# A graph network's last layer stored before its norm, and the norm done on the way to the scatter

## The chip, the cores and the metric

One core of a Trainium2 chip. The time is the device time of one launch in microseconds, the median of three runs. The engines are TensorE (PE; PEld is its weight load), VectorE (DVE), ScalarE (ACT), GpSimd (POOL, which here only issues indirect DMAs) and SyncE (SP, whose queue issues all other loads and stores). Sixteen DMA engines move what they issue.

## The reference

`x` has 100000 nodes of 64 features, and there are 50000 edges sorted by `dst`. Four blocks run one after the other, each followed by a residual and a layer norm; the last is the one that is changed.

```python
def _L3_gnn_ref(in_feat, src, dst, W_pool, b_pool, W_self, W_neigh, bias):
    h = in_feat
    for l in range(3):
        m = jax.nn.relu(h[src] @ W_pool[l] + b_pool[l])
        agg = jax.ops.segment_max(m, dst, num_segments=n)
        agg = jnp.where(jnp.isfinite(agg), agg, 0.0)
        h = h @ W_self[l] + agg @ W_neigh[l] + bias[l]
        if l < 2:
            h = jax.nn.relu(h)
    return h
x = _layernorm(x + _L3_gnn_ref(x, src, dst, ...), axis=-1)
```

A node without incoming edges gets `agg = 0`. All is float32.

## The kernel before

Edges and nodes are cut into 98 groups each. An edge group is 512 edges (`ET` = 4 tiles of 128), a node group 1024 nodes (`NT` = 8). Every table in DRAM has one row for each node, as if it had no incoming edge, and one row for each edge; the row of the last edge of a destination is that node's true value. A program is a list of stages (`PHASES`), one after the other: `l0`, `l1`, `l2a`, `r1`, `r2`, `l2c`, then `l3a`, `l3b`, `l3c` (the three layers above), and `scatter`. In each layer stage both the edge groups and the node groups go through:

- Edges: GpSimd gathers 4 x 128 rows of the table before into `stack` (L712), SyncE loads the edge's own rows (L579) and the segment mask (`side`, L557). TensorE transposes (L815), ScalarE copies out (L1036, L1043), TensorE forms the message (L913), VectorE takes the running maximum with a scan (L1564), TensorE combines (L854) into PSUM.
- Nodes: SyncE loads `nrows` (L590), TensorE transposes (L825) and multiplies (L872).

In `l3a` and `l3b` a relu follows and the rows are stored. In `l3c` the end is longer. Edges: VectorE adds the bias out of PSUM into `res` (L1473) and the residual from T3 (L1479, loaded by L564), ScalarE squares (L1116), VectorE reduces (L1509), ScalarE takes the root (L1138), VectorE inverts (L1529) and scales (L1538), and SyncE stores to the table FA (L601). Nodes: the same with `nres` (L1487, L1501, L1130, L1522, L1146, L1545, L1551) and a store to the output `out_rows` (L605); their T3 rows come by L568. `scatter` then loads each edge group of FA (L611), after all stores of `l3c`, and GpSimd scatters its rows to `out_rows` (L679); rows of edges that aren't the last of their destination have an index out of bounds and are dropped.

The order of work on each engine is fixed by hand. `run_skewed` takes pairs (ahead, step); turn g of an engine's loop does each step in the order listed, for group g + ahead. `lead(p)` holds the numbers. On VectorE in `l3c` a turn is: scan (g+2), reduction of the edges (g), reduction of the nodes (g), bias and residual of the edges (g+1), inverse and scaling of the edges (g), bias and residual of the nodes (g+1), inverse and scaling of the nodes (g). On SyncE it is: own rows (g+5), `side` (g+4), stores of edges and nodes (g), `nrows` (g+5), T3 rows (g+3). SyncE waits in this order and on each step's semaphore; everything behind a waiting step waits too.

Buffers: `stack`, `wide_rows`, `side`, `nrows` and `shared` (the T3 rows) have four of each (`RING`), `res` and `nres` two. So `add_up` and `add_up_nodes` for group g wait until the store of group g-2 has landed:

```python
dve.wait_ge(*s["nout_summed"].after(ph, g))
dve.wait_ge(*nstored.after(ph, gr.back(2)))
last = V.tensor_tensor((nvres if p.hidden else nres)[b][:, :, 0:D], ...)
```

Between stages `barrier` makes SyncE, GpSimd and VectorE wait for all stores of the stage before.

## Time and profile before

| | |
|---|---|
| median of 3 runs | 6517.67 us (6514.2 to 6518.33) |
| profiled execution | 6521.85 us, span of its core 6520.1 us |
| granted TensorE clock, mean | 0.818 of full speed |
| busy: PE, DVE, ACT, POOL | 4487.1, 4188.6, 2384.5, 4679.1 us |
| `l3c`, first gather to first scatter | 5406.4 to 6007.0 us |
| `scatter`, first to last scatter | 6007.0 to 6512.3 us |

Times in the trace are microseconds from the span's start; "mean ns" is nanoseconds. An engine's busy time leaves out register, branch and semaphore instructions and the issuing of DMAs by SyncE. Records of an engine can overlap by a little: the next instruction's start, not the duration, says what one costs. L12 is line 12 of the kernel. "idle <- X" or "A <- X" names what ended a wait.

### The profile page before, as it was taken

How to read it: one execution, taken by the hardware profiler on the slowest of the kernel's cores; microseconds unless marked ns; L12 is line 12 of the kernel's file. 1: busy time of each engine (PE TensorE's matmuls, PEld its weight loads, DVE VectorE, ACT ScalarE, POOL GpSimd, SP SyncE). 2: the span in 40 equal slices, each digit the busy share in tenths (PEclk: the TensorE clock that was granted, in tenths of full speed). 3: DMA queues.
4: the chain of work that ended last, by engine and by line, in shares of the span. 5: the costliest groups of instructions: out<-in, count | busy, mean ns of one | idle time of the engine just before them, and what ended most of it. 6: DMA issues, size and time to landing. Idle time of an engine off the chain costs nothing.

```text
span 6520.1 us, 124499 instructions
## 1 busy us (share of the span) xinstructions
PE 4487.1 (69%) x24961; PEld 3159.8 (48%) x24961; DVE 4188.6 (64%) x11602; ACT 2384.5 (37%) x4915; POOL 4679.1 (72%) x4343
## 2 busy tenths in 40 slices
PE   9802776776888777776988855558888887886000
PEld 7602666665555444444655534444554555664000
DVE  9913998887444788785776659994444447997000
ACT  6501554554444211111221124435555554554000
POOL 6767776776766578776877777757776776665777
PEclk9956887877999888888999975559999998887555
DMA  8994776776777555556876659987776777886111
GB/s 129 132 54 112 211 211 187 207 206 187 216 216 217 116 81 85 78 81 112 157 147 132 132 133 268 266 253 204 210 206 195 211 210 209 246 246 199 46 46 41
DMA packets 1434339, 1075.07 MB, mean 165 GB/s; under 512 B 906210, under 2 KB 1087778, under 8 KB 1434236
## 3 DMA queue, kind: packets, MB, share of 16 engines
q1 hardware_dynamic: 1107820, 931.20, 49.7%
q0 software_dynamic: 225952, 141.24, 17.1%
q10 hardware_dynamic: 100464, 1.61, 2.7%
q14 instruction: 81, 0.66, 0.0%
q8 instruction: 22, 0.36, 0.0%
HBM read 710.83 MB, written 391.04 MB: 169 GB/s over the span
## 4 chain that ended last, share of the span: by engine, by line
POOL 22%; issue 12%; DMA 9%; DVE 7%; PE 2%; SPq 2%; DVEq 1%; POOLq 0%; ACT 0%; ACTq 0%
POOL stack L712 11%; DMA T<-summed,idx_sum 5%; POOL T L698 5%; POOL out_rows L679 4%; DVE nres L1501 2%; DVE key L1564 1%; DMA T<-res 1%; DMA T<-nres 1%; DMA FA<-res 1%; DVE res L1479 1%; DVE nres L1487 1%; POOL T L692 1%; DVE res L1473 1%; DVE nres L1551 1%; DVE nstat_var L1522 1%
## 5 line engine op out<-in xcount | busy, mean ns | idle before, releaser
L815 PE MATMUL bank<-eye,stack 128*128 128x128 f32 x2744 | 518.2, 321 | 936.1 <-DVE idx_src_own L1363 297.0
L1564 DVE TENSOR_TENSOR_SCAN key<-side,key,bank 64x512 f32<-64x512 f32 x686 | 870.5, 1269 | 272.7 <-PE bank L913 251.9
L712 POOL DMA_INDIRECT stack<-G,idx_src_own x784 | 758.2, 967 | 320.8 <-issue 260.0
L712 POOL DMA_INDIRECT stack<-T,idx_src_own x784 | 747.9, 954 | 295.0 <-issue 294.7
L815 PEld LDWEIGHTS bank<-eye,stack 128*128 128x128 f32 x2744 | 356.2, 163 | 1041.4 <-issue 1040.6
L941 PE MATMUL bank<-wide,brows 128*68 128x512 f32 (+5 forms) x1568 | 694.1, 593 | 0.2 <-ACT brows L1086 0.2
L1051 ACT ACTIVATE wide_n<-bank 128x512 f32<-128x512 f32 x686 | 412.0, 601 | 573.3 <-PE bank L825 560.7
L698 POOL DMA_INDIRECT V<-summed,idx_sum x294 | 475.0, 1616 | 194.6 <-issue 128.6
L698 POOL DMA_INDIRECT T<-summed,idx_sum x294 | 467.2, 1589 | 198.4 <-DMA T<-summed,idx_sum 101.7
L1043 ACT ACTIVATE key<-bank 64x512 f32<-64x512 f32 x686 | 406.2, 592 | 309.8 <-PE bank L815 291.7
L662 POOL DMA_INDIRECT wide_rows<-in_x,edge_i x392 | 391.7, 999 | 168.4 <-issue 114.0
L679 POOL DMA_INDIRECT out_rows<-wide_rows,idx_out x392 | 385.4, 983 | 161.4 <-issue 120.9
L712 POOL DMA_INDIRECT got<-T,idx_src_own x392 | 370.5, 945 | 179.7 <-issue 117.1
L712 POOL DMA_INDIRECT got<-V,idx_src_own x392 | 392.2, 1000 | 128.5 <-issue 115.0
L1104 ACT COPY summed<-bank 128x272 f32<-128x272 f32 (+1 forms) x196 | 74.2, 378 | 1075.4 <-DMA V<-summed,idx_sum 615.4
L825 PE MATMUL bank<-eye,nrows 128*128 128x128 f32 x2744 | 461.7, 296 | 0.0
L712 POOL DMA_INDIRECT got<-XH,idx_src x392 | 370.1, 944 | 125.4 <-issue 118.9
L872 PEld LDWEIGHTS bank<-pair_self,wide_n 128*128 128x128 f32 x2352 | 311.7, 207 | 261.4 <-issue 261.4
L941 PEld LDWEIGHTS bank<-wide,brows 128*68 128x68 f32 (+1 forms) x1568 | 233.3, 157 | 393.5 <-issue 381.2
L825 PEld LDWEIGHTS bank<-eye,nrows 128*128 128x128 f32 x2744 | 371.9, 156 | 56.1 <-issue 56.0
L1395 DVE TENSOR_TENSOR_SCAN back<-side,back,bank 64x512 f32<-64x512 f32 x196 | 249.3, 1272 | 219.2 <-PE bank L801 202.7
L872 PE MATMUL bank<-pair_self,wide_n 128*128 128x128 f32 x2352 | 371.4, 305 | 0.0
(279 smaller groups left out, 10393.9 us busy)
## 6 DMA issues: line engine op xcount, KB each, us to landing
side<-same_d SPq DMA_DIRECT2D x784, 128.0 KB
T<-nres SPq DMA_DIRECT2D x294, 256.0 KB
nrows<-T SPq DMA_DIRECT2D x294, 256.0 KB
src_rows<-src_d SPq DMA_DIRECT2D x196, 256.0 KB
shared<-T SPq DMA_DIRECT2D x196, 256.0 KB
G<-nres SPq DMA_DIRECT2D x196, 256.0 KB
nrows<-G SPq DMA_DIRECT2D x196, 256.0 KB
T<-res SPq DMA_DIRECT2D x294, 128.0 KB
```

What stands on the lines that cost most here:

```text
L662: pool.indirect_dma_start(rrows[a.q][:, j, :], None, x, bass.IndirectOffsetOnAxis(edge_i[2][:, c:c + 1], 0)).then_inc(xa_in.sems[a.q], 16)
L679: pool.indirect_dma_start(out, bass.IndirectOffsetOnAxis(idx_all["out"][:, cols[j]], 0), rrows[q][:, j, :], None, bounds_check=NODES_PAD - ...
L698: pool.indirect_dma_start(table[p.rev_sum], bass.IndirectOffsetOnAxis(idx_all["sum"][:, at + j:at + j + 1], 0), summed[b][:, (j - 1) * w:j ...
L712: pool.indirect_dma_start(into[q][:, j, 0:w], None, table[p.fwd], bass.IndirectOffsetOnAxis(idx_all[p.fwd_idx][:, cols[j]], 0)).then_inc(g ...
L815: last = T.transpose(tile_of(bank[b][0:width, :], j), stack[q][:, j, 0:width], eye[:, :])
L825: last = T.transpose(bank[5][:, j * P:(j + 1) * P], nrows[q][:, 2 * j:2 * j + 2, :].rearrange("p j d -> p (j d)"), eye[:, :])
L872: last = T.matmul(nbank(p, b)[:, cols], nt[b][:, cols], pair[p.node_w][:, :], start=True, stop=True)
L941: last = T.matmul(bank[3][0:w, starts[k] - P:EG], brows[b][:, k, 0:w], equal[b][k], start=k == 0, stop=begins and k == ET - 1, skip_group_ ...
L1043: A.activation(key[b][D:P, :], bank[b][D:P, :], ACT.Relu if p.relu else ACT.Copy).then_inc(s["own_t_ready"].sem, 1)
L1051: A.activation(nt[b][:, :], bank[5][:, :], ACT.Relu if p.rev else ACT.Copy).then_inc(s["nt_ready"].sem, 1)
L1395: V.tensor_tensor_scan(back[b][:, ::-1], side[q][:, ::-1], bank[b][0:D, ::-1], back[1 - b][:, 0:1], ALU.mult, ALU.add).then_inc(s["back_re ...
L1564: V.tensor_tensor_scan(key[b][0:D, :], side[q][:, :], a, key[1 - b][0:D, EG - 1:EG], p.agg[0], p.agg[1]).then_inc(s["agg_ready"].sem, 1)
```

## The change

In `l3c` the edges now end with the bias add: `res` is stored to FA without residual and norm (`after="raw"`), and the add signals `res_ready`. All node steps of that stage are done `AHEAD` = 4 groups earlier against the edges. In `scatter` each group of FA and its rows of T3 are loaded into `wide_rows` and `shared`; VectorE adds them (`late_sum`), ScalarE squares, VectorE reduces, ScalarE takes the root, VectorE inverts, ScalarE scales in place with four activations (`late_scale`), and GpSimd waits for that (`normed`) instead of the load. SyncE and VectorE pass no barrier ahead of `scatter`; SyncE loads its first four groups in the last four turns of `l3c`, each after its own store, and GpSimd waits for the node stores only.

```diff
+AHEAD = 4
...
-            self_rows=before, resid="T3" if last else None, bias=f"bias{n}", after="ln" if last else "relu", out=name,
+            self_rows=before, bias=f"bias{n}", after="raw" if last else "relu", out=name,
...
-    PHASES.append(Phase("scatter", scatter=True))
+    PHASES.append(Phase("scatter", scatter=True, resid="T3", after="ln"))
...
+        n = AHEAD if p.after == "raw" else 0
+        return dict(load_rows=5 + scaled, load_side=4, load_nodes=(5 if p.node_w else 3) + n, load_resid=3,
+                    load_node_resid=3 + n, post_nodes=1 + n, end_nodes=n, store_nodes=n,
                     receive=3 + scaled, turn=3, message=3, scan=2, combine=2, post=1,
-                    turn_nodes=3 if p.node_bias else 2, combine_nodes=2 if p.node_bias else 1)
+                    turn_nodes=(3 if p.node_bias else 2) + n, combine_nodes=(2 if p.node_bias else 1) + n)
...
-                barrier(sp, n)
+                if not p.scatter:
+                    barrier(sp, n)
...
+                def load_node_resid(gr, p=p, ph=ph):
+                    g, b, q = gr.n, gr.q % 2, gr.q
                     if p.node_resid:
...
+                def store_nodes(gr, p=p, ph=ph):
+                    g, b, q = gr.n, gr.q % 2, gr.q
                     if p.nodes:
                         paced(sp, sp_pace, s["nres_ready"].after(ph, g))
                         sp.dma_start(node_rows(p.node_out)[g], (nvres if p.hidden else nres)[b][:, :, :].rearrange(
...
-                def load_out(gr, ph=ph):
+                def load_out(gr):
+
                     if not isinstance(gr.n, int) or gr.n >= RING:
-                        paced(sp, sp_pace, scattered.after(ph, gr.back(RING)))
+                        paced(sp, sp_pace, scattered.after("scatter", gr.back(RING)))
+                    paced(sp, sp_pace, stored.after("l3c", gr))
                     sp.dma_start(rrows[gr.q][:, :, :].rearrange("p j d -> p (j d)"),
-                                 edge_rows("FA")[gr.n]).then_inc(resid_in.sems[gr.q], 16)
+                                 edge_rows("FA")[gr.n]).then_inc(late_in.sems[gr.q], 16)
+                    paced(sp, sp_pace, s["resid_added"].after("scatter", gr.n - RING))
+                    sp.dma_start(resid[gr.q][:, :, :].rearrange("p j d -> p (j d)"),
+                                 edge_rows("T3")[gr.n]).then_inc(resid_in.sems[gr.q], 16)
+
+                def load_first(gr, ph=ph):
+
+                    if isinstance(gr.n, int) and gr.n >= GROUPS - RING:
+                        load_out(Group.of(gr.n - (GROUPS - RING)))
+
+                def load_late(gr):
+                    if not isinstance(gr.n, int) or gr.n >= RING:
+                        load_out(gr)
...
                 if p.scatter:
-                    run_skewed(sp, ((RING, load_out),))
+                    run_skewed(sp, ((RING, load_late),))
                 else:
                     a = lead(p)
-                    run_skewed(sp, ((a["load_rows"], load_rows), (a["load_side"], load_side), (0, store),
-                                    (a["load_nodes"], load_nodes), (a["load_resid"], load_resid)))
+                    first = ((0, load_first),) if p.after == "raw" else ()
+                    run_skewed(sp, (*first, (a["load_rows"], load_rows), (a["load_side"], load_side), (0, store),
+                                    (a["store_nodes"], store_nodes), (a["load_nodes"], load_nodes),
+                                    (a["load_resid"], load_resid), (a["load_node_resid"], load_node_resid)))
...
-                barrier(pool, n)
+                if p.scatter:
+                    wait(pool, *nstored.all("l3c"))
+                else:
+                    barrier(pool, n)
...
-                        pool.wait_ge(*resid_in.after(ph, a))
+                        pool.wait_ge(*s["normed"].after(ph, g))
...
-                        pe.wait_ge(*s["biased" if p.bias else "res_ready"].after(ph, g - 2))
+                        pe.wait_ge(*s["biased" if p.bias and p.after != "raw" else "res_ready"].after(ph, g - 2))
...
-                        if p.after != "relu":
+                        if p.after not in ("relu", "raw"):
...
+                def late_squares(gr, ph=ph):
+                    g, b, q = gr.n, gr.q % 2, gr.q
+                    act.wait_ge(*s["resid_added"].after(ph, g))
+                    act.wait_ge(*s["var_ready"].after(ph, g - 2))
+                    A.activation(sq[b][:, :, :], rrows[q][:, :, :], ACT.Square).then_inc(s["squared"].sem, 1)
+
+                def late_scale(gr, ph=ph):
+                    g, q = gr.n, gr.q
+                    act.wait_ge(*s["rstd_ready"].after(ph, g))
+                    for j in range(ET):
+                        last = A.activation(rrows[q][:, j, :], rrows[q][:, j, :], ACT.Copy, scale=stat["rstd"][:, j:j + 1])
+                    last.then_inc(s["normed"].sem, 1)
+
+                if p.scatter:
+                    run_skewed(act, ((0, roots), (1, late_squares), (0, late_scale)))
...
-                        order = [(0, roots), (a["turn"], evacuate), (0, roots_nodes), (a["turn"], evacuate_own),
-                                 (a["post"], squares), (a["post"], squares_nodes),
+                        order = [(0, roots), (a["turn"], evacuate), (a["end_nodes"], roots_nodes), (a["turn"], evacuate_own),
+                                 (a["post"], squares), (a["post_nodes"], squares_nodes),
...
-                                        ALU.add).then_inc(s["biased"].sem, 1)
+                                        ALU.add).then_inc(s["res_ready" if p.after == "raw" else "biased"].sem, 1)
...
+                if n and not p.scatter:
...
+                def late_sum(gr, ph=ph):
+                    g, b, q = gr.n, gr.q % 2, gr.q
+                    dve.wait_ge(*late_in.after(ph, gr))
+                    dve.wait_ge(*resid_in.after(ph, gr))
+                    settle(dve, dve_pace)
+                    V.tensor_tensor(rrows[q][:, :, :], rrows[q][:, :, :], resid[q][:, :, :],
+                                    ALU.add).then_inc(s["resid_added"].sem, 1)
+
+                def late_inverse(gr, ph=ph):
+                    g, b, q = gr.n, gr.q % 2, gr.q
+                    dve.wait_ge(*s["std_ready"].after(ph, g))
+                    dve.wait_ge(*s["normed"].after(ph, g - 1))
+                    V.reciprocal(stat["rstd"][:, :], stat["std"][:, :]).then_inc(s["rstd_ready"].sem, 1)
+
+                if p.scatter:
+                    run_skewed(dve, ((1, late_sum), (0, variance), (0, late_inverse)))
...
-                        order = [(a["scan"], scan), (0, variance), (0, variance_nodes), (a["post"], add_up),
-                                 (0, normalise), (a["post"], add_up_nodes), (0, normalise_nodes),
+                        order = [(a["scan"], scan), (0, variance), (a["end_nodes"], variance_nodes), (a["post"], add_up),
+                                 (0, normalise), (a["post_nodes"], add_up_nodes), (a["end_nodes"], normalise_nodes),
```

Not shown: the lists of semaphores that go with it, and the same three new names in `lead` and the orders of the other stages, with the numbers they had.

## Rows read from the trace of the kernel before

**Rows 1.** Stages `l3b`, `l3c`, `l1`: length; busy PE, PEld, DVE, ACT, POOL; clock, DMA, GB/s
```profile
4910.00:5390.00 480.00, 427.47 (x2295) 250.72 (x2296) 218.48 (x285) 282.19 (x479) 362.94 (x385) 0.98 0.73 207
5500.00:5900.00 400.00, 336.42 (x1773) 249.38 (x1773) 377.01 (x752) 217.80 (x477) 270.85 (x273) 0.83 0.85 246
1150.00:1550.00 400.00, 293.27 (x1896) 271.48 (x1896) 347.51 (x711) 209.87 (x472) 304.05 (x315) 0.81 0.73 207
```

**Rows 2.** GpSimd's groups in `l3b`, `l3c`, `l1`: busy us, mean ns, idle before them
```profile
L712 POOL DMA_INDIRECT stack<-G,idx_src_own x385 | 363.3, 944 | 117.4 <-issue 117.1 <-PE bank L815 0.3
...
L712 POOL DMA_INDIRECT stack<-G,idx_src_own x273 | 270.9, 992 | 129.1 <-issue 76.8 <-PE bank L815 52.3
...
L712 POOL DMA_INDIRECT stack<-T,idx_src_own x315 | 304.1, 966 | 96.0 <-issue 96.0
```

**Rows 3.** The edges' bias add in `l3c`: ns min/median/max, first and last start
```profile
L1473 DVE TENSOR_TENSOR res<-bank,brow_bias x98: 393/406/426, 5426.6 to 5995.8; 128x256 f32<-128x256 f32 x98
```

**Rows 4.** Waits of `l3c`, 5430 to 5990: us in total, times, longest
```profile
DVE nres L1487 <- DMA out_rows<-nres: 2.6, 7, 0.5
```

**Rows 5.** Timeline of one turn of `l3c`: start, us, instruction
```profile
5749.24 0.69 DVE L1551 TENSOR_TENSOR nres<-nres,nstat_rstd 128x512 f32<-128x512 f32 x1
...
5750.18 0.35 SPq L605 DMA_DIRECT2D out_rows<-nres  x1
...
5751.04 0.38 DVE L1509 TENSOR_REDUCE stat_var<-sq 128x4 f32<-128x256 f32 x1
...
5751.35 0.67 DVE L1522 TENSOR_REDUCE nstat_var<-nsq 128x8 f32<-128x512 f32 x1
...
5751.94 0.41 DVE L1473 TENSOR_TENSOR res<-bank,brow_bias 128x256 f32<-128x256 f32 x1
...
5752.94 0.42 DVE L1538 TENSOR_TENSOR res<-res,stat_rstd 128x256 f32<-128x256 f32 x1
...
5753.86 0.69 DVE L1487 TENSOR_TENSOR nres<-bank,brow_bias 128x512 f32<-128x512 f32 x1 [0.50 <-DMA out_rows<-nres]
...
5754.43 0.37 SPq L601 DMA_DIRECT2D FA<-res  x1
...
5755.43 0.69 DVE L1551 TENSOR_TENSOR nres<-nres,nstat_rstd 128x512 f32<-128x512 f32 x1
...
5756.37 0.35 SPq L605 DMA_DIRECT2D out_rows<-nres  x1
...
5759.56 0.68 DVE L1487 TENSOR_TENSOR nres<-bank,brow_bias 128x512 f32<-128x512 f32 x1
```

**Rows 6.** DMAs in the chain that ended last: start of issue, us until landed
```profile
5390.65 3.54 DMA stack<-G,idx_src_own
...
5707.62 3.38 DMA FA<-res
...
5750.18 3.60 DMA out_rows<-nres
...
5849.65 3.80 DMA out_rows<-nres
...
6001.83 2.00 DMA out_rows<-nres
```

**Rows 7.** Timeline of `l1`: a node store and the bias add after it
```profile
1305.80 0.34 SPq L605 DMA_DIRECT2D T<-nres  x1
...
1308.44 0.68 DVE L1487 TENSOR_TENSOR nres<-bank,brow_l 128x512 f32<-128x512 f32 x1
```

**Rows 8.** GpSimd's first gather of `l3c`
```profile
5406.43 0.94 POOL L712 DMA_INDIRECT stack<-G,idx_src_own  x1 [14.85 <-issue]
```

**Rows 9.** The scatters: ns, first and last start; issue to landing
```profile
L679 POOL DMA_INDIRECT out_rows<-wide_rows,idx_out x392: 982/983/1016, 6007.0 to 6512.3; - x196
...
DMA to landing us min/median/max: 2.1/2.2/2.6
```

**Rows 10.** A square of 128x256 on ScalarE, 5500 to 5900
```profile
L1116 ACT ACTIVATE sq<-res 128x256 f32<-128x256 f32 x69 | 28.7, 417 | 3.5 <-DVE res L1479 0.8 <-issue 0.7
```

More of the change, by code:

```diff
@@ L211, in lead @@
         if p.rev:
-            return dict(load_rows=6, load_side=5, load_nodes=6, load_resid=3, receive=4, turn=4, scan=3, match=2,
-                        back=2, dedupe=1, last=0, post=1, turn_nodes=3, combine_nodes=2)
+            return dict(load_rows=6, load_side=5, load_nodes=6, load_resid=3, load_node_resid=3, receive=4,
+                        turn=4, scan=3, match=2, back=2, dedupe=1, last=0, turn_nodes=3, combine_nodes=2, post_nodes=1,
+                        end_nodes=0, store_nodes=0)
         scaled = 1 if p.scale else 0
-        return dict(load_rows=5 + scaled, load_side=4, load_nodes=5 if p.node_w else 3, load_resid=3,
+        n = AHEAD if p.after == "raw" else 0
+        return dict(load_rows=5 + scaled, load_side=4, load_nodes=(5 if p.node_w else 3) + n, load_resid=3,
+                    load_node_resid=3 + n, post_nodes=1 + n, end_nodes=n, store_nodes=n,
                     receive=3 + scaled, turn=3, message=3, scan=2, combine=2, post=1,
-                    turn_nodes=3 if p.node_bias else 2, combine_nodes=2 if p.node_bias else 1)
+                    turn_nodes=(3 if p.node_bias else 2) + n, combine_nodes=(2 if p.node_bias else 1) + n)
     with ctx:
@@ L344, in graph_kernel @@
                 ("agg_ready", agg_ph), ("back_ready", rev_ph), ("mrows_ready", hid_ph),
-                ("biased", which(lambda p: p.bias and p.after != "relu")), ("nbiased", which(lambda p: p.node_bias)),
+                ("biased", which(lambda p: p.bias and p.after not in ("relu", "raw"))), ("nbiased", which(lambda p: p.node_bias)),
                 ("resid_added", which(lambda p: p.resid)), ("nresid_added", which(lambda p: p.node_resid)),
@@ L348, in graph_kernel @@
                 ("rstd_ready", ln_ph), ("nrstd_ready", nln_ph), ("rstd2_ready", ["l0"]),
-                ("res_ready", out_ph), ("nres_ready", node_ph)):
+                ("res_ready", out_ph), ("normed", scat_ph), ("nres_ready", node_ph)):
             steps[name] = Step(sem(name), phases)
@@ L368, in graph_kernel @@
         rows_in = Arrivals(ringof("rows_in"), which(lambda p: p.self_rows))
-        resid_in = Arrivals(ringof("resid_in"), which(lambda p: p.resid or p.scatter))
+        resid_in = Arrivals(ringof("resid_in"), which(lambda p: p.resid))
+        late_in = Arrivals(ringof("late_in"), scat_ph)
         nrows_in = Arrivals(ringof("nrows_in"), node_ph)
@@ L1147, in roots_nodes @@
                                      scale=1.0 / D).then_inc(s["nstd_ready"].sem, 1)
-                if not p.scatter:
+                def late_squares(gr, ph=ph):
[11 more added lines that the diff above has]
+                    run_skewed(act, ((0, roots), (1, late_squares), (0, late_scale)))
+                else:
                     a = lead(p)
@@ L1565, in scan @@
                                              p.agg[0], p.agg[1]).then_inc(s["agg_ready"].sem, 1)
-                if n:
+                if n and not p.scatter:
                     barrier(dve, n)
@@ L1575, in _ @@
                     link(V.reciprocal(counts, counts))
-                if not p.scatter:
+                def late_sum(gr, ph=ph):
[12 more added lines that the diff above has]
+                    run_skewed(dve, ((1, late_sum), (0, variance), (0, late_inverse)))
+                else:
                     a = lead(p)
@@ L1580, in _ @@
                         order = [(a["scan"], scan_back), (a["match"], match),
-                                 (a["post"], add_up_nodes), (a["receive"], receive_rev)]
+                                 (a["post_nodes"], add_up_nodes), (a["receive"], receive_rev)]
                     elif p.hidden:
-                        order = [(a["scan"], scan), (a["post"], message_rows), (a["post"], add_up_nodes),
+                        order = [(a["scan"], scan), (a["post"], message_rows), (a["post_nodes"], add_up_nodes),
                                  (a["receive"], receive)]
                     else:
-                        order = [(a["scan"], scan), (0, variance), (0, variance_nodes), (a["post"], add_up),
-                                 (0, normalise), (a["post"], add_up_nodes), (0, normalise_nodes),
+                        order = [(a["scan"], scan), (0, variance), (a["end_nodes"], variance_nodes), (a["post"], add_up),
+                                 (0, normalise), (a["post_nodes"], add_up_nodes), (a["end_nodes"], normalise_nodes),
                                  (a["receive"], receive)]
```

## The prediction

> **What bounds the kernel now.** I read the stage table first. In `l3c` VectorE (DVE) works 377 of 400 us and the DMA engines are at 0.85; in `l3b`, which has the same gathers and no norm, the DMA share is 0.73 and in `l1` 0.73 [rows 1]. GpSimd (POOL) issues a gather in 944 ns in `l3b` and is never idle but for the 0.30 us between two (117.1 us by 385): 4 x 1.249 = 4.99 us a group. In `l3c` it waits 52 us of 400 for TensorE's transposes, so it is not the limit there [rows 2]. The groups of `l3c` come every (5995.8 - 5426.6) / 97 = 5.87 us, by the bias add of the edges [rows 3]. So `l3c` goes at VectorE's pace, and `scatter` at GpSimd's: 392 scatters from 6007.0 to 6512.3, 1.292 us each [rows 9].
>
> Then one turn of VectorE's loop, in order of time [rows 5]. From one scaling of the nodes (L1551) to the next it takes 5755.43 - 5749.24 = 6.19 us, of which 0.50 is a wait for the store of `nres`; the work alone is 5.69. The reader should see a second limit in the same rows. L1487 of a group writes the buffer that the group two before left from, and that group was scaled in the turn just before. The store is issued 0.94 us after L1551 starts, it lands L later, 0.08 on L1487 starts, and 1.57 after that comes the next L1551. So no turn is shorter than 2.59 + L. Here L is 3.60 and the turn 6.19. Today L1487 waits only 7 times in 95 turns [rows 4], because between L1551 and L1487 lie 4.12 us of other work (4.62 less the wait).
>
> **What the change takes off VectorE in `l3c`.** The reduction L1509 costs 5751.35 - 5751.04 = 0.31. From L1473 to L1487 it is 1.92, less the wait of 0.50 and less the bias add's own 0.41: 1.01 for the residual add, the reciprocal and the scaling [rows 5]. Together 1.32, so the work of a turn falls to 4.37 us. ScalarE loses a square and a root, SyncE one of seven issues a group (the 128 KB of T3), and the DMA engines those bytes; none of these sets the pace.
>
> The bias add now signals `res_ready` and its store goes out one SyncE turn later than it is made. SyncE issues it 5754.43 - 5750.18 = 4.25 us after the node store [rows 5], about 3.6 with one issue less, and such a store takes 3.38 here [rows 6]. It is wanted two turns on, at the turn plus about 2.4 us after L1551. At turns of 5 us or more that is a wait of 0.6 at most, and it lies ahead of L1487, inside the wait reckoned next. I cost it at nothing; without that cover it would be those 0.6 us a group.
>
> **What then sets the turn.** Three candidates.
> (a) VectorE's work, 4.37.
> (b) GpSimd. Its gathers take 944 ns in `l3b`, 966 in `l1` and 992 in `l3c` [rows 2]. VectorE's operations with two inputs in SBUF are 0, 1.11 and 2.22 us a group in these stages (L1551 0.69 and L1538 0.42 in `l1` [rows 5], and in `l3c` also the two residual adds L1501 and L1479, of the same shapes); the slowing is 0.09 and 0.19 us a group, so some 0.08 us for each us. After the change 1.38 remain: 4.99 + 0.12 = 5.11 us.
> (c) The node store. L1551 to L1487 is 4.62 - 0.50 - 1.32 = 2.80 us of work, less 0.94 and 0.08, so the store is waited for whenever L is above 1.8. It always is: with nothing else under way L is 2.00 [rows 6]. The turn is 2.59 + L. AHEAD = 4 moves all node steps by the same four groups, so their order within a turn, and this loop, stay.
>
> The trace names no L but where it was waited for, so it is bounded. Below: 2.00 idle. Under the load of `l1`, 400 / 315 x 4 = 5.08 us a group and DMA share 0.73 [rows 1, 2], one store issued at 1305.80 let its successor start at 1308.44, so L was at most 2.64 [rows 7]. Above: the landings that VectorE waited for in `l3c` are 3.60 and 3.80, those it did not wait for were down within the room they had, as in 5759.56 - 5756.37 = 3.19 [rows 5]; those of the two waits are [rows 6]. The new stage moves 384 KB of T3 less 128 KB; at 5.3 us a group its DMA share lies between the two stages, near 0.86. I take 2.76, between 2.64 and 3.19 and nearer the lower since the T3 edge load is gone from the same queue: a turn of 5.35. Bounds: 5.11 (GpSimd takes over, L up to 2.5) and 6.39 (L = 3.80 every time).
>
> The idle row has 2.00 us for 256 KB [rows 6]. The Trainium skill, DMA: Bandwidth & Descriptors, section Anatomy of one DMA, gives a fixed 2.0 us and bytes over 436 GB/s, an estimate of 2.6 for this store, which is above the idle row but below what `l3c` shows; by it the turn would be 5.19 and the gain some 15 us larger. The same page, section Latency and other measured facts, has HBM's own latency at 0.2 us on average and 2 us at high load; that rule speaks against the change, for it allows an L of nearly 4, with which the turn would be over 6 us and the kernel slower.
>
> **The ends of the stage.** Four turns with nodes alone now run first, while the gathers fill. I charge 2 us for it: the edges' first transpose may find TensorE with node work. The last four turns have edges alone; I put them at 3 us, an estimate from the 5.35 less the three node operations on VectorE between L1487 and the next L1551's end (1.57 + 0.69), since nothing is stored from `nres` any more. So the last bias add comes at 5426.6 + 2 + 93 x 5.35 + 12 = 5938.2. The first four FA and T3 loads are issued in these turns and are there. What follows on the path: bias add 0.41, sum 0.42, square 0.42, reduction 0.31, root and reciprocal 0.5, four scalings of 128x64, an estimate of 0.2 each from the square's 0.417 for 256 columns and a start-up in it [rows 5, 10], and hand-overs of 0.1: about 4 us, taken as 4.5. Scattering starts at 5942.7 instead of 6007.0, when it had waited for the last node store, down at 6003.83, and then 3.2 us for the first load and its own start [rows 6, 9]. That is 64 us.
>
> **In `scatter`** group g+1's buffer is loaded after group g-3 has left it. Its last scatter lands 2.2 us after its start [rows 9], two loads take 2.6 (2.00 as the idle store, and one more issue of 0.6), then sum, reduction, root, reciprocal and four scalings with hand-overs, 3.3 (the order sums g+1 before it finishes g). That is 1.2 + 2.6 + 3.3 = 7.1 us after GpSimd leaves group g-3, and it needs group g only after two more groups, 10.3. So the four new operations and the second load hide behind GpSimd's 5.17 us a group with 3 us to spare. What shows is the two-input sum, 0.42 x 0.08 = 0.035 us a group, 3.5 us in all. If the chain took 1 us more than its 3 us of cover, each group would cost 0.33 and the stage 33 us.
>
> **Sum.** Profiled execution 6521.85 - 64.3 + 3.5 = 6461; the median of the runs is 4.2 lower than that execution, so 6457. Each 0.1 us of the turn is 9.3 us.
>
> **Rivals.**
> (1) GpSimd bound, L up to 2.5 under load: the last gather starts at 5406 + 97.75 x 5.11 = 5906 [rows 8], lands 3.54 later [rows 6], the scan and the bias add come some 5 after that, 4.5 more to the first scatter: 5919, and 6433. For it: gathers in `l3b` and `l1` show GpSimd as the limit as soon as VectorE has slack [rows 1, 2]. Against: 2.8 us of room for a store that was seen at 3.6.
> (2) L near 3.2, what the unwaited stores of `l3c` allow at most: turn 5.75, 6494.
> (3) The other side: the wait at L1487 grows with the load instead of shrinking. From a turn of about 6.0 (L = 3.4) the saving of the ends is eaten; at L = 3.80 the turn is 6.39 and scattering starts 93 x 6.39 + 5445.1 = 6039, so 6554. For it: 3.60 and 3.80 stand in the rows [rows 6]. Against: 88 of 95 turns did not wait, with room like the 3.19 us above [rows 4, 5].
> (4) The ring in `scatter` is the limit, by more than its 3 us of cover: at 2 us over, 66 us back, 6520, no change.
>
> **How the numbers follow.** Forecast (turn 5.2 to 5.55) 0.46; (1) 0.22; (2) and up to a turn of 5.8, 0.19; (3) 0.08; (4) 0.05. The range reaches from (1) to (2): 6430 to 6496. A difference under 0.2%, 13 us, is what a measurement of this kernel can't tell from none. Faster: forecast, (1), (2): 0.87. Same: half of (4) and the break-even part of (3), 0.05. Slower 0.08.
>
> **What would show it.** Right: groups of `l3c` every 5.2 to 5.5 us; VectorE idle about 1 us a group, and nearly all of it ahead of L1487 with the node store as releaser; SyncE waiting for L1551; gathers at 970 ns and GpSimd waiting for TensorE; the first scatter near 5943; scatters 1.29 to 1.30 us apart. Wrong: no wait at L1487 and GpSimd never idle (1); TensorE's message as the releaser of the scan, which would mean that its clock and not the store sets the turn; GpSimd waiting for `normed` in `scatter` (4).

## The result and the profile after

The changed kernel is faster. Timed in turns on one chip it took 6473.83 us (median of 19 runs, 6452.51 to 6525.37) against 6549.98 us of the kernel before (19 runs, 6514.2 to 6572.98). The ratio is 0.9918, 95% interval 0.9897 to 0.9939, so some 53 us of 6517.67, with 40 to 67 inside the interval: 6464 us where the forecast had 6457. The profiled execution has a span of 6453.8 us.

The median of one and the same kernel moves by tens of microseconds from one session to the next, and the spans of two executions do too, for a reason outside the change. In this pair `r1`, a stage that the change does not touch, ran from 2192.3 to 2969.7 in the changed kernel and from 2190.5 to 2985.1 before (first and last start of its scatter-adds), 17 us less. GpSimd waits there for its own scatter-adds to land, and that wait is not the same twice:

```profile
POOL V L698 <- DMA V<-summed,idx_sum: 65.7, 59, 2.3
```
(That is of the kernel before; columns as in [rows 4].) The same wait in the changed kernel:
```profile
POOL V L730 <- DMA V<-summed,idx_sum: 46.8, 51, 2.3
```

With smaller differences the other way the changed kernel came to `l3c` 11.0 us earlier, at 5395.48 instead of 5406.43 [rows 8]. That part of the 66.3 us between the spans is not the change's. I therefore compare stages from here on: from the first gather of `l3c` to the first scatter, and from the first scatter to the last. Before, these are 600.6 and 505.3 us [rows 8, 9]; after, 544.1 and 506.3. The change is worth 56.4 - 1.0 = 55.4 us in this pair, which agrees with the ratio.

The lines of after that answer to [rows 1]: length; busy PE, PEld, DVE, ACT, POOL; clock, DMA share, GB/s.

```profile
5500.00:5850.00 350.00, 301.35 (x1706) 226.23 (x1706) 285.31 (x457) 168.96 (x328) 267.02 (x265) 0.88 0.83 245
5900.00:5920.00 20.00, 16.10 (x105) 11.74 (x104) 17.31 (x29) 9.86 (x19) 11.97 (x12) 1.00 0.81 234
5920.00:5940.00 20.00, 10.89 (x35) 6.63 (x32) 10.74 (x22) 6.65 (x19) 0.39 (x1) 0.53 0.39 121
```

VectorE fell from 94% busy to 82%, at nearly the same DMA share (0.83, before 0.85). GpSimd's gathers in the same 350 us (as in [rows 2]), the edges' bias add in `l3c` (as in [rows 3]) and the scatters with their landing (as in [rows 9]):

```profile
L744 POOL DMA_INDIRECT stack<-G,idx_src_own x265 | 268.6, 1013 | 83.3 <-issue 79.6 <-PE bank L847 3.7
...
L1520 DVE TENSOR_TENSOR res<-bank,brow_bias x98: 390/424/427, 5418.0 to 5935.1; 128x256 f32<-128x256 f32 x98
...
L711 POOL DMA_INDIRECT out_rows<-wide_rows,idx_out x392: 983/984/1188, 5939.6 to 6445.9; - x196
...
DMA to landing us min/median/max: 2.1/2.2/3.3
```

Two things are to be seen. The wait for TensorE's transposes on GpSimd has gone from 52.3 us in 400 to 3.7 in 350. And a gather now takes 1013 ns instead of 992, so four of them with the 0.30 between two fill 5.25 us of a turn. The waits of `l3c`, 5430 to 5900, beside which [rows 4] has 2.6 us in 7 times:

```profile
POOL stack L744 <- issue: 106.1, 348, 0.3
DVE nres L1534 <- DMA out_rows<-nres: 44.9, 76, 1.8
DVE res L1520 <- DMA FA<-res: 21.2, 44, 1.1
POOL stack L744 <- PE bank L847: 7.0, 6, 2.1
DVE key L1611 <- PE bank L945: 6.2, 9, 1.8
```

The node store is waited for 76 times, where before it was 7, and in the chain that ended last its flight is 40.5% of 5430 to 5900, where before it was 3.9%. Half of VectorE's 89 us of idle time there is this wait, 21.2 us are the edge store's. Some landings in that chain, in the stretch where they alternate most (start of issue, us until landed):

```profile
5608.57 2.94 DMA out_rows<-nres
5614.07 2.72 DMA out_rows<-nres
5619.42 3.69 DMA out_rows<-nres
5625.74 2.05 DMA out_rows<-nres
5630.39 3.74 DMA out_rows<-nres
...
5690.95 4.15 DMA out_rows<-nres
```

The end of the stage, from the timeline of 5917 to 5939:

```profile
5917.56 1.08 PE L886 MATMUL bank<-stack_conv,key 128*128 128x64 f32 x8 [1.02 <-DVE key L1611]
5917.92 0.41 DVE L1520 TENSOR_TENSOR res<-bank,brow_bias 128x256 f32<-128x256 f32 x1
...
5926.44 1.27 DVE L1611 TENSOR_TENSOR_SCAN key<-side,key,bank 64x512 f32<-64x512 f32 x1 [2.15 <-PE bank L945]
...
5929.73 1.97 PE L945 MATMUL bank<-got_t,pool_w 65*64 65x512 f32 x2
5931.73 1.27 DVE L1611 TENSOR_TENSOR_SCAN key<-side,key,bank 64x512 f32<-64x512 f32 x1 [3.71 <-PE bank L945]
...
5933.15 1.94 PE L886 MATMUL bank<-stack_conv,key 128*128 128x64 f32 x8 [1.46 <-DVE key L1611]
5935.13 0.42 DVE L1520 TENSOR_TENSOR res<-bank,brow_bias 128x256 f32<-128x256 f32 x1 [1.80 <-PE bank L886]
...
5936.99 0.30 ACT L1170 ACTIVATE stat_std<-stat_var,eps 128x4 f32<-128x4 f32 x1 [0.65 <-DVE stat_var L1556]
```

The matmuls at 5917.56 and at 5933.15 are the same eight products for two groups, in 1.08 and in 1.94 us. From 5920 to 5940 the granted clock is 0.53 in the windows above, so TensorE is near its lower level of 1.2 GHz; from 5900 to 5920 it was 1.00. GpSimd had issued its last gather at 5914.45, and TensorE fell from 16.1 us busy in 20 to 10.9.

### The profile page after: what moved, and what is told of

The parts are those of the page before. It is cut to its first block, busy times and chain, and to the rows that moved or that the text cites. A ratio compares the mean times of both kernels' runs of the same rounds, so it can differ in the third digit from the quotient of the medians.

```text
span 6453.8 us, 125785 instructions
## 1 busy us (share of the span) xinstructions
PE 4460.6 (69%) x24961; PEld 3142.8 (49%) x24961; DVE 4165.6 (65%) x11504; ACT 2489.3 (39%) x5307; POOL 4698.8 (73%) x4343
## 4 chain that ended last, share of the span: by engine, by line
POOL 20%; issue 12%; DMA 11%; DVE 7%; PE 2%; SPq 1%; DVEq 0%; POOLq 0%; ACT 0%; ACTq 0%
POOL stack L744 11%; DMA T<-summed,idx_sum 5%; POOL T L730 5%; POOL out_rows L711 4%; DMA out_rows<-nres 3%; DVE nres L1548 2%; DVE nres L1598 1%; DMA T<-res 1%; DVE nres L1534 1%; DVE key L1611 1%; DMA T<-nres 1%; POOL T L724 1%; DVE res L1520 0%; DVE res L1526 0%; PE bank L945 0%
## 5 line engine op out<-in xcount | busy, mean ns | idle before, releaser
L1170 ACT ACTIVATE stat_std<-stat_var,eps 128x4 f32<-128x4 f32 x392 | 116.1, 296 | 772.4 <-DVE stat_var L1556 564.2
```

## The experiments

Theory A: the turn of `l3c` is 2.59 us plus the round trip L of the node store, since `nres` has two buffers. Theory B: GpSimd sets it. Both are near: after's turn is (5917.92 - 5418.0) / 93 = 5.375 us, and GpSimd's gathers alone would give 5.25. So the buffers were doubled first. All stage numbers below are first gather to first scatter of `l3c`, one profiled execution each; the changed kernel itself was profiled a second time (last experiment) and came to 546.2 where it had been 544.1, and another kernel gave 519.5 and then 524.4. So differences of 2 us mean nothing, and one of 5 us in a single execution is not shown.

**Four buffers of `nres` in the last layer.** The two more are views of a tile that is idle then.

```
         nres = [sb(f"nres{b}", [P, NT, D]) for b in two] + [
+            wide[:, k * NT * D:(k + 1) * NT * D].rearrange("p (j d) -> p j d", d=D) for k in two]
...
-                        dve.wait_ge(*nstored.after(ph, gr.back(2)))
+                        dve.wait_ge(*nstored.after(ph, gr.back(RING if deep(p) else 2)))
```

> The changed kernel with four buffers of nres instead of two in l3c (the other two lie in an unused tile), so the bias add of a node group waits for the store of four groups before. Profile of the changed kernel: groups of l3c every 5.37 us, VectorE waits 44.9 us for node stores, GpSimd waits only 7.0 us for TensorE and issues a gather every 1.317 us, 5.27 us a group. Theory A, the store's round trip sets the turn: the waits at the node bias add vanish and the turn falls to GpSimd's own pace without the lengthened gathers, 5.1 us, so l3c is some 25 us shorter. Rival B, GpSimd's gathers set the turn, and the wait for the store only fills VectorE's slack: the waits at L1534 vanish too, but the turn stays at 5.27 or above and the stage is at most 10 us shorter; VectorE then waits for TensorE instead.

Measured: 6405.68 us (4 runs) against 6482.56 of the kernel before beside it, ratio 0.9855 (0.9807 to 0.9904). Waits of the stage, 5430 to 5850, and GpSimd's group there:

```profile
POOL stack L751 <- issue: 97.8, 321, 0.3
PE bank L854 <- DMA stack<-G,idx_src_own: 59.1, 54, 2.1
DVE res L1527 <- DMA FA<-res: 21.7, 34, 1.5
DVE key L1618 <- PE bank L952: 20.1, 40, 1.9
POOL stack L751 <- PE bank L854: 0.9, 3, 0.3
...
L751 POOL DMA_INDIRECT stack<-G,idx_src_own x324 | 322.1, 994 | 98.8 <-issue 97.8 <-PE bank L854 0.9
```

The wait for the node store is gone and the stage is 524.1 us, 20 us shorter, where rival B allowed 10 at most: A is right for the changed kernel. Two more readings agree. The 93 turns between the first and the 94th bias add take 5.17 us each, with two buffers 5.375. And in the changed kernel an edge group's bias add fell further and further behind its own last gather, from 18.7 us in the first group to 26.9 at the 57th, while TensorE never waited for a gather to land; with four buffers it stays 12 to 18 us behind. With two buffers GpSimd was the faster engine, and the four buffers of `stack` let it run ahead. The next limit is in the same lines. GpSimd waits for nothing but its own issue (0.9 us for TensorE in 420), and now TensorE waits for the gathers: 4 x (0.994 + 0.30) = 5.18 us a group. So B is right once A's wait is taken away, only 0.2 us a turn below it: in the chain that ended last the gathers and their issue are now 85% of the stretch.

**What slows the gathers: VectorE's operations, or the traffic.** In one kernel, two stages that have no norm. `l3a` gets a load of 256 KB more a group into a buffer that it doesn't use, `l3b` an addition of two SBUF tiles on VectorE whose result nobody reads.

```
+                def load_extra(gr, p=p, ph=ph):
...
+                    sp.dma_start(nresid[q][:, :, :].rearrange("p j d -> p (j d)"),
+                                 node_rows("T3")[g]).then_inc(nresid_in.sems[q], 16)
...
+                    if ph == "l3b":
+                        V.tensor_tensor(nsq[b][:, :, :], nresid[0][:, :, :], nresid[1][:, :, :], ALU.add)
```

> What lengthens the gathers? In l3a and l3b of the changed kernel they take 947 ns, in l3c 1013 ns. Here l3a gets one more 256 KB load a group by SyncE's queue (as in l3c), and l3b gets one more VectorE addition of two inputs in SBUF, 128x512, a group (0.69 us); both results are unused. Theory P, a gather that starts while VectorE runs an operation with two inputs in SBUF waits for its end: gathers stay at 947 ns in l3a and go to 980 to 1015 ns in l3b, which gets 13 to 27 us longer. Rival D, the load on the DMA engines lengthens them: 980 ns or more in l3a, whose DMA share goes from 0.73 to about 0.83, and 947 in l3b.

Measured (a single run, 6425.17 us): `l3a` in 4420 to 4830 and `l3b` in 4900 to 5340, the DMA share being the last but one number of a window.

```profile
4420.00:4830.00 410.00, 361.04 (x1969) 212.35 (x1968) 187.76 (x247) 241.90 (x410) 310.03 (x329) 0.99 0.88 262
4900.00:5340.00 440.00, 381.65 (x2080) 222.99 (x2078) 251.76 (x348) 264.89 (x433) 334.80 (x346) 1.00 0.72 207
...
L750 POOL DMA_INDIRECT stack<-T,idx_src_own x329 | 310.7, 944 | 100.3 <-issue 99.7 <-PE bank L853 0.6
L750 POOL DMA_INDIRECT stack<-G,idx_src_own x346 | 335.2, 969 | 105.4 <-issue 105.4
```

In the changed kernel the same windows have DMA shares of 0.74 and 0.73 and gathers of 946 ns in both:

```profile
L744 POOL DMA_INDIRECT stack<-T,idx_src_own x328 | 310.3, 946 | 100.0 <-issue 100.0
...
L744 POOL DMA_INDIRECT stack<-G,idx_src_own x353 | 333.9, 946 | 107.7 <-issue 106.5 <-PE bank L847 1.2
```

Traffic at 0.88 leaves a gather at 944 ns; one addition of 0.68 us a group makes the mean 969, or 0.09 us more for the four. That is the right direction and less than expected (980 to 1015); from its first gather to the next stage's, `l3b` is 514.1 us instead of 505.1, and `l3a` 504.4 instead of 508.2. How a single one is held shows in the changed kernel's timeline of `l3c`:

```profile
5539.51 0.69 DVE L1598 TENSOR_TENSOR nres<-nres,nstat_rstd 128x512 f32<-128x512 f32 x1
5539.64 1.38 POOL L744 DMA_INDIRECT stack<-G,idx_src_own  x1 [0.31 <-issue]
...
5543.41 0.69 DVE L1548 TENSOR_TENSOR nres<-nres,shared 128x512 f32<-128x512 f32 x1
5543.84 1.08 POOL L744 DMA_INDIRECT stack<-G,idx_src_own  x1 [0.30 <-issue]
...
5549.93 0.69 DVE L1598 TENSOR_TENSOR nres<-nres,nstat_rstd 128x512 f32<-128x512 f32 x1
5550.23 1.21 POOL L744 DMA_INDIRECT stack<-G,idx_src_own  x1 [0.30 <-issue]
```

These gathers start 0.56, 0.26 and 0.39 us before the addition or scaling ends, and take 0.44, 0.14 and 0.27 us more than 0.94: each is late by what was left of the operation, less 0.12. The count over the whole stage says the same. Of the changed kernel's 392 gathers in `l3c`, 98 start inside such an operation (residual add or scaling of the nodes), and 83 of them take more than 0.97 us, each late by what was left of the operation less 0.12, to within 0.02 us. Of the 294 others none takes more than 0.95, though VectorE was busy with its scan, its reductions or an addition out of PSUM at the start of many. The other 15 lose next to nothing: they start within 0.04 us of the operation's start, or when less than 0.14 of it is left. Together the 98 are 24.7 us longer.

The Trainium skill, SBUF — State Buffer, section Who interferes with whom, says that a VectorE instruction with two SBUF inputs contends with a GpSimd instruction that reads SBUF, and calls the port pair that the two share an exclusive lock. The three rows and the count agree. The same section infers that such an instruction does not hold up the making of a DMA's descriptors; what part of a gather is held no run here shows, but its issue is held, and the measurement decides.

**No lead for the nodes.** `AHEAD = 4` becomes `AHEAD = 0`, everything else stays.

> The changed kernel with AHEAD = 0: only the edges' end is moved to scatter, the nodes stay where they were. Theory: the lead of the nodes changes nothing within a turn, only the ends: the last four turns carry node work again (5.4 us instead of the 4.3 us that the last four took in the changed kernel's profile), and scatter must wait for the last node store, about 2.5 us after the last bias add plus 2 us in flight; the first edges' bias add comes 2 us earlier. Sum 4 to 8 us longer than the changed kernel. Rival: the lead is what takes the node work out of the edges' chain, and without it the turn itself is longer: 20 us or more.

Measured: ratio 0.992 (0.9891 to 0.995), stage 543.8 us. Not longer at all. The first bias add came 19.4 us after the first gather instead of 22.5, and the handoff from the last bias add to the first scatter took 8.8 us instead of 4.5, since the last groups' node steps stand ahead of the scatter's first sum:

```profile
5922.19 0.42 DVE L1520 TENSOR_TENSOR res<-bank,brow_bias 128x256 f32<-128x256 f32 x1 [1.05 <-DMA FA<-res]
5922.81 0.69 DVE L1534 TENSOR_TENSOR nres<-bank,brow_bias 128x512 f32<-128x512 f32 x1 [0.20 <-DMA out_rows<-nres]
...
5926.88 0.75 DVE L1628 TENSOR_TENSOR wide_rows<-wide_rows,shared 128x256 f32<-128x256 f32 x2
...
5931.02 1.02 POOL L711 DMA_INDIRECT out_rows<-wide_rows,idx_out  x1 [30.45 <-ACT wide_rows L1191]
```

The lead costs 3.1 us at the start, saves 4.3 at the handoff and 2.1 in the last four turns (17.2 against 19.3). What eats the rest is 93 turns of 5.375 instead of 5.336 us, 3.7 us, and that is no more than one kernel's turns differ between executions (5.375 and 5.406 for the changed one).

**A barrier between the last layer and the output scatter.** The loads of the first four groups wait for the whole of `l3c`.

```
-                if not p.scatter:
-                    barrier(sp, n)
+                barrier(sp, n)
...
-                    if isinstance(gr.n, int) and gr.n >= GROUPS - RING:
-                        load_out(Group.of(gr.n - (GROUPS - RING)))
+                    return
...
-                    run_skewed(sp, ((RING, load_late),))
+                    run_skewed(sp, ((RING, load_out),))
```

> The changed kernel, but SyncE waits for all stores of l3c before it loads the first groups of scatter, as the kernel before did. Theory: the first load then starts 2 us after the last edge store is issued, lands 2 us later with the T3 load 0.6 behind, and the chain of sum, square, reduction, root, reciprocal and scaling (4.1 us) follows: the first scatter comes 5 us later against the last bias add than the 4.5 us of the changed kernel. Rival: hidden anyway, no difference.

Measured: ratio 0.9901 (0.9866 to 0.9936). The handoff is 9.6 us instead of 4.5, as expected of the loads' round trip; the stage is 546.2, 2 us longer, since the 93 turns happened to be 3.8 us shorter in this execution. So the loads ahead of the barrier are worth 5 us at the handoff; the ratio can't tell them from nothing.

**Four buffers of `nres` in the kernel before.** If the store had been a hidden part of the old limit, the stage would have become clearly shorter there too.

> The kernel before with four buffers of nres in l3c. Theory: before the change VectorE's own work, 5.69 us a turn, set l3c, and the store's round trip was covered but for the few waits that the profile showed (2.6 us in 7 turns): the turn goes from 5.87 to about 5.84 us, the stage is up to 5 us shorter. Rival: the round trip already held the turn before the change, and the turn falls to 5.7 or less, 15 us or more.

Measured: ratio 1.0016 (0.998 to 1.0052), stage 594.1, 6.5 us shorter. VectorE in 5550 to 5850:

```profile
5550.00:5850.00 300.00, 257.32 (x1350) 190.96 (x1350) 284.55 (x569) 165.52 (x363) 206.90 (x208) 0.82 0.86 249
```

It works 284.6 of 300 us. The stage came out a little shorter than the 5 us expected, far from the rival's 15, and by not much more than one kernel's own spread. The old limit was VectorE's work; the buffer count became the main limit only through the change.

**The lead alone, on the kernel before.** Node steps four groups ahead, the edges finished in `l3c` as before.

```
+AHEAD = 4
...
+        n = AHEAD if p.name == "l3c" else 0
+        return dict(load_rows=5 + scaled, load_side=4, load_nodes=(5 if p.node_w else 3) + n, load_resid=3,
+                    load_node_resid=3 + n, post_nodes=1 + n, end_nodes=n, store_nodes=n,
```

> The kernel before with the nodes of l3c four groups ahead and nothing else: residual and norm of the edges stay in l3c. Theory: the turn stays 5.87 us; the four last turns lose their node work and the first bias add of the edges comes some 2 us later, so the stage from first gather to first scatter (600.6 us) is 5 to 10 us shorter. Rival: the lead costs or gives nothing, as it did when taken out of the changed kernel (544.1 against 543.8 us).

Measured: ratio 0.9982 (0.9945 to 1.0019), stage 601.3 against 600.6. The first bias add is 4.7 us later (24.9 us after the first gather, before 20.2) and the handoff 3.5 us shorter (7.7, before 11.2). Whichever way the edges are finished, the lead gives nothing that can be measured. Of the change's 56.4 us in the stage, 48.1 are the 93 turns (5.893 us before, 5.375 after), which the edges' work that left VectorE shortened; the last four turns give 4.0 and the handoff 6.7, and the later start takes 2.3 back.

**Four buffers of `nres` and of `res`.**

```
         res = [sb(f"res{b}", [P, ET, D]) for b in two] + [
+            wide[:, 1024 + k * ET * D:1024 + (k + 1) * ET * D].rearrange("p (j d) -> p j d", d=D) for k in two]
...
-                        dve.wait_ge(*stored.after(ph, gr.back(2)))
+                        dve.wait_ge(*stored.after(ph, gr.back(RING if p.name == "l3c" else 2)))
```

> The changed kernel with four buffers each of nres and res in l3c. With four of nres alone the turn was 5.154 us, VectorE still waited 21.7 us for the stores of FA and GpSimd issued continually at 994 ns a gather plus 0.30. Theory: GpSimd sets the turn now, so taking away the waits for FA as well changes nothing by itself: turn 5.10 to 5.17. Rival: the waits for FA are on the path, and the turn falls by up to 0.2 us, to GpSimd's 5.0.

Measured: ratio 0.9882 (0.9847 to 0.9917), stage 519.5, and in the repeat below 524.4. GpSimd's group of 5550 to 5850:

```profile
L755 POOL DMA_INDIRECT stack<-G,idx_src_own x233 | 229.1, 983 | 71.0 <-issue 70.7 <-PE bank L858 0.3
```

4 x (0.983 + 0.305) = 5.15 us a group: GpSimd alone. The wait for the edge store had been cover, not cost.

**Scaling the nodes on ScalarE, beside both sets of buffers.** It takes one two-input operation a group off VectorE, and with it off GpSimd's port.

```
+                def scale_nodes(gr, p=p, ph=ph):
+                    a = nres[nb(p, gr)]
+                    act.wait_ge(*s["nrstd_ready"].after(ph, gr.n))
+                    for j in range(NT):
+                        last = A.activation(a[:, j, :], a[:, j, :], ACT.Copy, scale=nstat["rstd"][:, j:j + 1])
```

> As the kernel with four buffers of nres and res, but the nodes' scaling in l3c is done by ScalarE in eight activations of 128x64, so VectorE has one operation with two inputs in SBUF a group instead of two. Theory P, such an operation holds back a gather that starts within it: gathers go from about 994 to 970 ns and the turn from 5.15 to 5.08, 7 us. Rival: ScalarE, at 2.6 us of work a group plus 8 x 0.267 = 2.1, becomes so full that its copies for TensorE come late, and the turn grows past 5.3 us.

Measured: slower than the kernel before, ratio 1.0128 (1.0074 to 1.0181); the stage is 682.6 us, 163 more than without this edit. Waits and GpSimd's group of 5550 to 5850:

```profile
POOL stack L755 <- PE bank L858: 91.9, 45, 3.6
DVE nstat_rstd L1614 <- ACT nstat_std L1189: 68.7, 41, 2.5
PE bank L956 <- ACT got_t L1079: 63.1, 44, 2.0
DVE key L1635 <- PE bank L956: 53.5, 44, 1.9
...
L755 POOL DMA_INDIRECT stack<-G,idx_src_own x177 | 171.6, 969 | 132.4 <-PE bank L858 91.9 <-issue 40.5
```

The gathers fell from 983 to 969 ns, as the port has it. But eight scalings of 128x64 hold ScalarE for 2.0 us in one piece, and its copy for TensorE (`got_t`) and its root for VectorE stand behind them. The waits fit that account; another order of ScalarE's steps was not tried. A cost that is small as a share of ScalarE (193 us busy of 300) is large in the order of one turn.

**The changed kernel and both sets of buffers again, on one chip.**

> The changed kernel itself, beside the next two on one chip. Its last-layer stage should again have a turn of 5.3 to 5.4 us and last 542 to 547 us from the first gather to the first scatter, whatever the earlier stages do; the ratio to the kernel before near 0.992. If the stage comes out several us away from 544.1, the stage itself varies between executions, and differences of 5 us or less between kernels mean nothing.

> Four buffers of nres in the last layer, repeated. If the 20 us of the first execution are real: stage 522 to 527 us, turn 5.13 to 5.18, and a ratio 0.003 below that of the changed kernel run beside it. Rival: the first execution's ratio of 0.9855 was mostly the earlier stages' luck, and the two ratios differ by less than 0.001.

> Four buffers of nres and of res in the last layer, repeated. GpSimd's rule (four gathers of 0.98 to 0.99 us and 0.30 between them, 5.13 to 5.16 a turn) leaves 2 to 5 us over four buffers of nres alone: stage 517 to 523 us. Rival: nothing left to gain, stage 522 to 527 us as with nres alone.

| kernel | ratio to before | first to last gather | last gather to first scatter | stage |
|---|---|---|---|---|
| changed, first | 0.9918 (0.9897 to 0.9939) | 519.0 | 25.2 | 544.1 |
| changed, again | 0.9919 (0.9893 to 0.9945) | 518.0 | 28.2 | 546.2 |
| four `nres`, first | 0.9855 (0.9807 to 0.9904) | 507.3 | 16.8 | 524.1 |
| four `nres`, again | 0.9893 (0.985 to 0.9935) | 507.9 | 16.5 | 524.4 |
| four of both, first | 0.9882 (0.9847 to 0.9917) | 503.0 | 16.5 | 519.5 |
| four of both, again | 0.9885 (0.9843 to 0.9928) | 507.0 | 17.4 | 524.4 |

The 20 to 22 us of four `nres` buffers in the stage repeat, and the ratio is 0.0026 lower in the same session (17 us), though the intervals of the ratios overlap: the runs' own spread outside the stage is larger than the gain. Seen from GpSimd, half of it is that the gathers end 11 us earlier, and the other half that the first scatter follows the last gather by 17 instead of 25 us. Seen from VectorE, all of it lies in the 93 turns (5.375 and 5.406 us with two buffers, 5.171 and 5.135 with four): with two, the edges' work came later and later behind the gathers, and that delay was paid at the end. Four buffers of `res` beside them can't be told from nothing. The three kernels are the ones shown before, unchanged.

## Why the prediction was right or wrong

The mechanism was right: the node store's round trip sets the turn, and VectorE waits for it. **The step that failed is the term for the last four turns, 4 x 3 = 12 us; they took 17.2.** The term for `scatter` was off the other way, 3.5 us where 1.0 came. In sum, 6464 us came where 6457 was forecast. The steps, each against the first profile of after:

- **VectorE no longer sets the turn, the node store does: right.** 93 turns took 499.9 us, 5.375 each (forecast 5.35). VectorE idles ahead of L1534 with the node store as releaser, 76 times, and four buffers take the wait away. By 2.59 + L the mean L would be 2.79 us (taken: 2.76). Read from the counts of the stores' own semaphores, which the trace holds for all 98, it is 2.70, from 2.02 to 4.55; the other 0.09 are waits of other kinds and were not split up. That the turn came out within 0.03 us is partly luck: 2.76 was picked in a range from 2.64 to 3.19. The prediction also held that the trace of before names an L only where it was waited for. The same counts give all 98 of before: mean 2.62, from 2.00 to 3.90, 7 of them above 3.5. The 3.60 and 3.80 of [rows 6], from which rival (3) was built, were that tail. The Trainium skill, DMA: Bandwidth & Descriptors, section Anatomy of one DMA, has 2.0 us plus bytes over 436 GB/s as the fit for a DMA that GpSimd issues, by which the prediction estimated 2.6; this store is issued by SyncE, took 2.00 us with nothing else under way and 2.70 in the mean here, so that the estimate came near is no support for the fit.
- **The edge store costs nothing: right in effect.** L1520 waits 21.2 us for it, in 44 turns, ahead of L1534; what ends later is the node store, and four `res` buffers gained at most 5 us once and none the second time. But the edge store's wait is not small in itself, a quarter of VectorE's idle time, and "nearly all of it ahead of L1487" was wrong: that is half.
- **Start of the stage: right.** First bias add 22.5 us after the first gather, 2.3 more than before (taken: 2).
- **Last four turns at 3 us each: wrong.** They took 5935.13 - 5917.92 = 17.2 us, not 12: 5.00, 4.72, 5.29 and 2.20. The step reckoned with VectorE's list of operations alone, and without the nodes in all four. In the first of them VectorE still has the last node group, its bias add (5918.98) 0.66 us late for the store before it; that costs 2.0 of the 5.2. In the next two the scan waits 2.15 and 3.71 us for TensorE's product L945. TensorE has nothing beside the edges there, its granted clock is 0.53, its products L886 take 1.94 us instead of 1.08 and L945 1.97 instead of 1.07, and the chain from one scan to the next goes through both (5926.44 to 5931.73, 5.3 us). An estimate from these durations puts that chain at 3.5 us with the clock at 1.00, so the lower clock is some 3.5 of the 5.2. The last turn is 0.8 shorter than forecast. This is read from one trace; no run kept the clock up. Counted from the first gather, the first scatter was 7.8 us later than forecast (544.1 against 5942.7 - 5406.4 = 536.3): these turns are 5.2 of it, 93 x 0.025 = 2.4 are the turn, and 0.3 the start.
- **Handoff at 4.5: right**, 4.48.
- **Scatter stage +3.5: too much.** It is +1.0. The scatters' median is 984 ns against 983. The price of 0.08 us for each us of the sum was the wrong kind of price: only a scatter that starts inside the sum is held, and 2 of the 98 sums have one (1.07 and 1.19 us). Rival (4) is ruled out: GpSimd waits only for its own issue there, with the first scatter the one exception.
- **Rival (1)'s price was wrong.** The slowing of the gathers was put at 0.08 us for each us of two-input operations, from means over stages. What counts is how many gathers start inside one and how early: in `l3c` of before 92 gathers are longer than 0.97 us, with 2.22 us of such operations a group, and in after 83, with only 1.38. After's gathers take 1013 ns, not about 974, so GpSimd's own limit was 5.25 us a turn and not 5.11 ("gathers at 970 ns and GpSimd waiting for TensorE" was wrong too: it waited 7 us in 470), and with the store's wait gone it is still 5.15 to 5.19: 524 us of stage, where rival (1) had 5919 - 5406.4 = 513. The right mechanism beat it by only 0.1 to 0.2 us a turn; that the forecast took the store was right, and it put some 23 us of stage between the two (536.3 less 513), where the runs have 20 between after's stage and the one that GpSimd sets.
- **What else moved.** The lead of the nodes was reckoned into the ends; undone, it changes nothing that can be measured.

The sum: 2.4 + 0.3 + 5.2 - 2.5 = 5.4 us above the forecast in the profiled stages; by the ratio, 6464 against 6457, a difference that the interval of the ratio (40 to 67 us gained) does not resolve. The failed term is seen in the trace, not in the total.

Counted like this, the gathers hold little more that is unexplained. In the two executions with two `nres` buffers, 98 and 97 gathers of the stage start inside a two-input operation and are 24.7 and 20.8 us longer together; in the two with four, 102 and 96, and 19.0 and 19.6 us. So what differs is how early in the operation they start, and one kernel's two executions differ in that as much as the kernels do. That the wait for the store shifts VectorE's operations against the gathers is not shown. Nor was it tried to keep TensorE's clock up in the last four turns.

## What to carry to other kernels

When work is taken off the engine that sets the pace, look for the double buffer whose round trip was hidden under that work: here the turn went from 5.87 us to 5.375, a fixed part of 2.59 and the store's 2.7 us with a small rest, and two more buffers took another 20 us off the stage. Take the store's time from all its completions and not from the ones that were waited for, which are the slow ones. Price the last turns of a stage by the chain through TensorE at the durations that it shows at its lower clock: here the work that kept it busy ended first. And before an operation is moved to an idle engine, look at what stands behind it in that engine's order of one turn, not at its share of busy time.

## What the runs showed that I had not expected

- A gather whose issue starts inside a VectorE operation with two SBUF inputs takes 0.94 us plus what is left of it less 0.12 (1.38, 1.08 and 1.21 us, and 80 more in the stage), unless it starts within 0.04 us of the operation's start; no other gather is longer than 0.95. One more such operation of 0.68 us a group raises the mean from 946 to 969 ns, while a DMA share of 0.88 instead of 0.74 leaves it at 944.
- The stores of 256 KB under a DMA share of 0.83 took from 2.02 to 4.55 us, 2.70 in the mean, and in one stretch alternated between about 3.7 and 2.05 from one group to the next. Before, at a share of 0.85, the mean was 2.62.
- Scatter-adds of an untouched stage made GpSimd wait 46.8, 65.7 and 71.0 us in three executions (the changed kernel, the one before, and the changed one again), which is more than many changes are worth.
- Eight scalings of 128x64 on ScalarE take 2.0 us together, four of them 1.06: 0.25 to 0.27 each, where I had put 0.2.
